# Narrow attention scores from upper and lower float16 parts, with keys staged by GpSimd

### Which function is being tuned?

```python
kv_c = kv @ W_kvc                      # (4, 512, 128)
q_c = q @ W_dq                         # q = layernorm(x), (4, 512, 192)
q_nope = (q_c @ W_uq).reshape(b, lq, H, HD).transpose(0, 2, 1, 3)      # H = 16, HD = 128
q_rope = _rope((q_c @ W_qr).reshape(b, lq, H, R).transpose(0, 2, 1, 3), lq)   # R = 64
k_nope = (kv_c @ W_uk).reshape(b, lk, H, HD)
v = (kv_c @ W_uv).reshape(b, lk, H, HD)
k_rope = _rope(kv_c @ W_kr, lk)
scores = (einsum('bhqd,bkhd->bhqk', q_nope, k_nope) + einsum('bhqr,bkr->bhqk', q_rope, k_rope)) * scale
good = (k_ids <= qs) & (k_ids >= qs - 8)
attn = softmax(where(good, scores, -1e30), axis=-1)
x = x + einsum('bhqk,bkhd->bqhd', attn, v).reshape(b, lq, H * HD) @ W_o
x = x + ffn(layernorm(x))              # gate, value and output products with ternary weights
```

### What does the change do?

In the narrow branch the queries `ql`, `qrt` and the keys are held as upper and lower float16 parts, and each float32 score product becomes three float16 products (upper with upper, upper with lower, lower with a scaled upper). GpSimd makes the upper and the scaled parts of the next tile's keys, VectorE the lower ones and a copy into place. GpSimd rounds the rotated queries to float16; VectorE subtracts to get the lower parts of both kinds of queries. The subtraction that makes the lower part of the probabilities goes from VectorE to GpSimd. The rotary part of `project` goes ahead of the latent part, the keys are turned as two float16 parts, and a few scale factors are worked out once (`score_factors`).

```diff
+LOW = 4096.0
...
+        halves = win[:, 0:2 * LK].bitcast(F16)
+        keys, staged = halves[:, 0:9 * NARROW], halves[:, 9 * NARROW:18 * NARROW]
+        kk, st_kk = (k[:, 0:3 * NARROW].rearrange("p (s k) -> p s k", s=3) for k in (keys, staged))
+        kr3, st_kr = (k[:, 3 * NARROW:].rearrange("p (s n k) -> p s n k", s=3, n=2) for k in (keys, staged))
+        factors = sb("factors", [P, 18])
+        um, iu, w1, w2, qsc, lsc, nkn, sexp, nsexp, i34, u1i, nk12, pk12 = (factors[:, n:n + 1] for n in range(13))
+        rk, rk4 = factors[:, 14:16], factors[:, 16:18]
...
+        q16 = [q[:, :, :].rearrange("p h n -> p (h n)").bitcast(F16).rearrange("p (s h n) -> p s h n", s=2, h=GH) for q in ql]
+        qr16 = [q[:, :, :].rearrange("p h n -> p (h n)").bitcast(F16).rearrange("p (s h n) -> p s h n", s=2, h=GH // 2) for q in qrt]
...
+                    if W == 1:
+                        for n in range(2):
+                            mm = nc.tensor.transpose(ps_prep[0:KB, 0:P].bitcast(F16)[:, n * P:(n + 1) * P], kk[:, n, :], identh[:, :])
+                    else:
+                        for w in range(W):
+                            mm = nc.tensor.transpose(ps_prep[:, w * P:(w + 1) * P], kwin[:, w * P:(w + 1) * P], identf[:, :])
                     mm.then_inc(S["kt_done"], 1)
...
                 def project(i, g):
...
                     pe.wait_ge(S["qc_ready"], i + 1)
+                    wait(pe, S["rope_ab"], G)
+                    for j in range(GH // 2):
+                        c = g * GH // 2 + j
+                        o = ps_qb[:, j * P:(j + 1) * P]
+                        for w, q in ((0, 0), (0, 1), (1, 0)):
+                            nc.tensor.matmul(o, qr1[:, w, c, :], qcs[:, 0, q, :], start=(w + q == 0), stop=False)
+                        nc.tensor.matmul(o, qr2h[:, c, :], qcs[:, 1, 1, :], start=False, stop=False)
+                        mm = nc.tensor.matmul(o, qr2l[:, c % 4, :], qcs[:, 1 + c // 4, 0, :], start=False, stop=True)
+                    mm.then_inc(S["qr_done"], 1)
...
                     wait(pe, S["ql_ready"], G)
...
-                    wait(pe, S["rope_ab"], G)
-                    for j in range(GH // 2):
...
                 def scores(i, u):
...
                     if u == 0:
                         pe.wait_ge(S["win_ready"], i + 1)
+                        if W == 1:
+                            pe.wait_ge(S["keys_in"], i + 1)
                     bk = ps_s[u % 2]
                     nc.tensor.matmul(bk[:, 0:HU * KW], identb[:, :], mask[:, :].unsqueeze(1).to_broadcast([P, HU, KW]),
                                      start=True, stop=False)
-                    pair = min(2, HU)
                     for j in range(HU):
                         hh = s * HU + j
-                        nc.tensor.matmul(bk[:, j * KW:(j + 1) * KW], ql[g % 2][:, hh, :], kwin[:, :], start=False, stop=False)
-                        if j % pair == pair - 1:
-                            mm = nc.tensor.matmul(bk[:, (j + 1 - pair) * KW:(j + 1) * KW], qrt[g % 2][:, hh // 2, :],
-                                                  krz[:, hh % 2 + 1 - pair:hh % 2 + 1, :], start=False, stop=(j == HU - 1))
+                        o = bk[:, j * KW:(j + 1) * KW]
+                        if W > 1:
+                            nc.tensor.matmul(o, ql[g % 2][:, hh, :], kwin[:, :], start=False, stop=False)
+                            mm = nc.tensor.matmul(o, qrt[g % 2][:, hh // 2, :], krz[:, hh % 2, :], start=False, stop=(j == HU - 1))
+                            continue
+                        for q, k in ((0, 0), (0, 1), (1, 2)):
+                            nc.tensor.matmul(o, q16[g % 2][:, q, hh, :], kk[:, k, :], start=False, stop=False)
+                        if j % 2:
+                            for q, k in ((0, 0), (0, 1), (1, 2)):
+                                mm = nc.tensor.matmul(bk[:, (j - 1) * KW:(j + 1) * KW], qr16[g % 2][:, q, hh // 2, :],
+                                                      kr3[:, k, :, :], start=False, stop=(j == HU - 1 and q == 1))
                     mm.then_inc(S["sc_done"], 1)
...
                 def keys_out(i):
                     act.wait_ge(S["kt_done"], i + 1)
                     wait(act, S["pv_done"], i * NU)
-                    nc.scalar.activation(kvwin[:, 0, :, :], ps_prep[0:KB, 0:W * P].rearrange("p (w n) -> p w n", w=W),
-                                         ACT.Identity, scale=up[0:KB, 4:5]).then_inc(S["kv_hi"], 1)
+                    if W == 1:
+                        nc.scalar.copy(kvwin[:, :, 0, :], ps_prep[0:KB, 0:P].bitcast(F16).rearrange("p (s n) -> p s n", s=2)).then_inc(S["kv_ready"], 1)
+                    else:
+                        nc.scalar.activation(kvwin[:, 0, :, :], ps_prep[:, 0:W * P].rearrange("p (w n) -> p w n", w=W),
+                                             ACT.Identity, scale=up[:, 4:5]).then_inc(S["kv_hi"], 1)
 
                 def ql_out(i, g):
                     G = i * NG + g
                     act.wait_ge(S["ql_done"], G + 1)
                     wait(act, S["sc_done"], (G - 1) * W)
-                    nc.scalar.activation(ql[g % 2][:, :, :], ps_qa[:, :].rearrange("p (h n) -> p h n", h=GH),
-                                         ACT.Identity, scale=undo[:, 1:2]).then_inc(S["ql_ready"], 1)
+                    latent = ps_qa[:, :].rearrange("p (h n) -> p h n", h=GH)
+                    if W > 1:
+                        nc.scalar.activation(ql[g % 2][:, :, :], latent, ACT.Identity, scale=undo[:, 1:2]).then_inc(S["ql_ready"], 1)
+                        return
+                    nc.scalar.activation(q16[g % 2][:, 0, :, :], latent, ACT.Identity, scale=qsc).then_inc(S["lat_hi"], 1)
...
-                                                           scale=SCALE, bias=nm[u % 2][:, j:j + 1], accum_out=sm[u % 2][:, j:j + 1])
+                                                           scale=sexp, bias=nm[u % 2][:, j:j + 1], accum_out=sm[u % 2][:, j:j + 1])
...
                 def rope_add(i, g):
                     G = i * NG + g
                     pool.wait_ge(S["rope_ab"], G + 1)
+                    if W == 1:
+                        nc.gpsimd.tensor_tensor(tA[:, :, :], tA[:, :, :], tB[:, :, :], ALU.add).then_inc(S["rope_sum"], 1)
+                        pool.wait_ge(S["rope_sum"], G + 1)
+                        wait(pool, S["sc_done"], G - 1)
+                        nc.gpsimd.tensor_tensor(qr16[g % 2][:, 0, :, :], tA[:, :, :], pk12.unsqueeze(2).to_broadcast([P, GH // 2, P]),
+                                                ALU.mult).then_inc(S["rope_hi"], 1)
+                        return
                     wait(pool, S["sc_done"], (G - 1) * W)
                     nc.gpsimd.tensor_tensor(qrt[g % 2][:, :, :], tA[:, :, :], tB[:, :, :], ALU.add).then_inc(S["qr_ready"], 1)
+
+                def stage_keys(i):
+
+                    off = pool.value_load(off_i[0:1, bass.ds(i, 1)], min_val=0, max_val=TOK - NARROW)
+                    wait(pool, S["keys_in"], i)
+                    nc.gpsimd.tensor_tensor(st_kk[:, 0, :], kv_cT[:, bass.ds(off, NARROW)], up[:, 4:5].to_broadcast([P, NARROW]),
+                                            ALU.mult).then_inc(S["key_hi"], 1)
+                    nc.gpsimd.tensor_tensor(st_kr[:, 0, :, :], kropeT[:, bass.ds(off, NARROW)].unsqueeze(1).to_broadcast([P, 2, NARROW]),
+                                            rk.unsqueeze(2).to_broadcast([P, 2, NARROW]), ALU.mult).then_inc(S["key_hi"], 1)
+                    pool.wait_ge(S["key_hi"], 2 * i + 2)
+                    nc.gpsimd.tensor_tensor(st_kk[:, 2, :], st_kk[:, 0, :], nkn.to_broadcast([P, NARROW]), ALU.mult).then_inc(S["key_third"], 1)
+                    nc.gpsimd.tensor_tensor(st_kr[:, 2, :, :], st_kr[:, 0, :, :], nk12.unsqueeze(1).to_broadcast([P, 2, NARROW]),
+                                            ALU.mult).then_inc(S["key_third"], 1)
...
+                            pool.wait_ge(S["p_hi"], U + 1)
+                            nc.gpsimd.tensor_tensor(psplit[:, 1, :].rearrange("p (j k) -> p j k", j=HU)[:, :, 0:KW], p3,
+                                                    psplit[:, 0, :].rearrange("p (j k) -> p j k", j=HU)[:, :, 0:KW], ALU.subtract).then_inc(S["p_split"], 1)
...
+                        if W == 1 and u == 1 and not last:
+                            stage_keys(i + 1)
+
+                if W == 1:
+                    pool.wait_ge(S["score_scale"], 1)
+                    pool.wait_ge(S["qr_parts"], 1)
+                    stage_keys(0)
...
+            def score_factors():
+
+                tt, ts = nc.vector.tensor_tensor, nc.vector.tensor_scalar
...
+                ts(qsc, w1, 1.0 / LOW, None, ALU.mult)
+                ts(nkn, w1, -1.0 / LOW, None, ALU.mult)
+                ts(lsc, u1i, LOW, None, ALU.mult)
+                stepped(ts(sexp, i34, SCALE * LOW, 1e-25, ALU.mult, ALU.max))
```

(111 more changed lines are left out.)

### What did one profiled run look like?

How to read it: one execution, slowest core, us unless ns; L and a number is a source line. 1 busy time by engine, 2 the same in 40 slices (tenths; PEclk the granted TensorE clock), 3 DMA queues, 4 the chain that set the end, 5 groups by cost and what they waited for, 6 DMA issues and landing times.

```text
span 791.5 us, 16756 instructions
## 1 busy us (share of the span) xinstructions
PE 725.3 (92%) x5633; PEld 469.3 (59%) x5658; DVE 503.3 (64%) x1293; ACT 470.8 (59%) x1145; POOL 220.0 (28%) x377
## 2 busy tenths in 40 slices
PE   3865979999999999899999999999879999999994
PEld 1343467677777777687677777776534444444442
DVE  6666755566566556665566556557467777777752
ACT  0655555665665565466776676686645656666562
POOL 2053023232232233123232232132212334333231
PEclk9985899999999999999999999999999999999998
DMA  9976014424424324423424324424200000000000
GB/s 305 357 229 188 2 34 113 113 56 120 112 46 126 109 44 126 119 35 114 116 51 123 110 47 126 113 39 120 54 0 15 27 13 27 13 27 27 13 27 27
DMA packets 89428, 68.54 MB, mean 87 GB/s; under 512 B 71729, under 2 KB 74929, under 8 KB 89265
## 3 DMA queue, kind: packets, MB, share of 16 engines
q1 hardware_dynamic: 86064, 57.63, 26.7%
q0 software_dynamic: 3328, 10.49, 4.4%
HBM read 47.08 MB, written 4.19 MB: 65 GB/s over the span
## 4 chain that ended last, share of the span: by engine, by line
PE 77%; DVE 6%; issue 5%; ACT 4%; DMA 3%; POOL 2%; SPq 2%; DVEq 1%; another core or an unknown queue 0%; ACTq 0%; POOLq 0%
PE bank L529 18%; PE bank L606 14%; PE bank L624 7%; PE bank L476 5%; PE bank L518 5%; PE bank L505 5%; PE bank L507 4%; PE bank L411 3%; PE bank L485 2%; PE bank L450 2%; PE bank L477 2%; PE bank L478 2%; PE bank L615 2%; DMA vo<-in_ctxT 1%; PE bank L601 1%
## 5 line engine op out<-in xcount | busy, mean ns | idle before, releaser
L529 PE MATMUL bank<-vo,win 128*128 128x512 f16 x768 | 176.2, 379 | 3.9 <-DVE win L1296 3.9
L974 POOL TENSOR_TENSOR qrt<-tA,tB 128x256 f32<-128x256 f32 x64 | 46.4, 725 | 357.3 <-DVE tB L1289 357.3
L799 ACT ACTIVATE pr_all<-bank,nm 128x96 f32<-128x96 f32 x256 | 83.8, 339 | 103.2 <-DVE nm L1323 103.2
L529 PEld LDWEIGHTS bank<-vo,win 128*128 128x128 f16 x768 | 73.0, 98 | 80.8 <-DVE win L1296 5.2
L1308 DVE TENSOR_TENSOR psplit<-pr_all,psplit 128x384 f16<-128x384 f32 x64 | 35.7, 558 | 130.2 <-ACT psplit L774 130.2
L606 PE MATMUL bank<-tern,xnT 128*128 128x512 bf16 x495 | 113.6, 380 | 1.7 <-issue 1.1
L606 PEld LDWEIGHTS bank<-tern,xnT 128*128 128x128 bf16 x512 | 47.5, 98 | 60.1 <-issue 7.3
L476 PE MATMUL bank<-qcs,projw 128*128 128x128 f16 x768 | 75.3, 220 | 4.1 <-DVE qcs L1206 4.1
L505 PEld LDWEIGHTS bank<-win,ql 128*128 128x128 f32 x512 | 74.8, 193 | 5.6
L505 PE MATMUL bank<-win,ql 128*128 128x96 f32 x512 | 75.1, 270 | 0.0
L1447 DVE SCALAR_TENSOR_TENSOR vo<-bank,small,vo 128x512 f32<-128x512 f32 x64 | 47.9, 750 | 39.4 <-PE bank L606 34.4
(11 more groups left out here) (213 smaller groups left out, 1440.7 us busy)
## 6 DMA issues: line engine op xcount, KB each, us to landing
stage<-in_gate SPq DMA_DIRECT2D x16, 512.0 KB, 4.0
stage<-in_val SPq DMA_DIRECT2D x16, 512.0 KB, 4.8
stage<-in_outw SPq DMA_DIRECT2D x16, 512.0 KB, 5.8
vo<-in_ctxT SPq DMA_DIRECT2D x4, 1024.0 KB, 10.5
tern<-in_wo SPq DMA_DIRECT2D x1, 4096.0 KB, 24.7
stage<-in_uqT SPq DMA_DIRECT2D x1, 1536.0 KB, 14.5
x_all<-in_itok SPq DMA_DIRECT2D x1, 1024.0 KB, 5.2
pt_sb<-psplit SPq DMA_TRANSPOSE x64, 3.1
```

Of the source, the lines that this page charges most:

```text
L529: mm = nc.tensor.matmul(ps_out[:, :], ol[u % 2][:, q, j, :], vo[:, h, w, :], start=(h + w + q == 0), stop=(h == H - 1 and w == 1))
L799: ins = nc.scalar.activation(pr[u % 2][:, j * KW:(j + 1) * KW], ps_s[u % 2][:, j * KW:(j + 1) * KW], ACT.Exp, scale=SCALE, bias=nm[u % 2][ ...
```

### What were the times without the change?

| | |
|---|---|
| median of 3 runs | 791.52 us (789.7 to 793.0) |
| the profiled execution's own time | 793.33 us, span of its profile 791.5 us |
| TensorE (PE) busy | 725.3 us, 92% of the span |
| TensorE weight loads (PEld) | 469.3 us |
| VectorE (DVE) busy | 503.3 us, 64% |
| ScalarE (ACT) busy | 470.8 us, 59% |
| GpSimd (POOL) busy | 220.0 us, 28% |
| chain that ended last, by engine | PE 77%, DVE 6%, issue 5%, ACT 4%, DMA 3%, POOL 2% |

### What was predicted before the run?

The prediction took TensorE to set the time, as long as the other engines keep up. Its terms, 26 us saved less 3 for setup and 2 for waits, gave 21 us less: 770 us, range 756 to 786.

### Faster or slower?

The kernel now needs 1.2% less time.

The changed kernel took 783.23 us (median of 4 runs, 782.4 to 784.04), the kernel before 792.0 us in the same comparison: a ratio of 0.9882 (95% interval 0.9847 to 0.9918), 8.8 us or 1.2% faster. The forecast was 770 us.

What follows compares the result with a forecast made beforehand.

Steps and rivals of the forecast that it cites:

- What bounds the kernel: 64 rounds from about 125 to 560 us: TensorE sets the time, busy 173.11 of 175 us; what leaves its queue shortens the run.
- TensorE's saving: Score products: a pair of heads falls from 0.77 us to 0.59 or 0.50, 23 to 34 us in 64 rounds.
- The step that failed: Other engines beside TensorE: they lie near the path but should fit, with 2 us for waits here and there.
- The chain of the rotated queries: GpSimd's addition starts about 1.1 us earlier, ahead of a second GpSimd pass of some 0.73 us and a VectorE subtraction.
- The way to the other side: Rotated queries or GpSimd's probabilities' subtraction end 0.6 us late every round: 38 us on top, about 804 us; slower 0.11.
- Setup: Ahead of the rounds: small added VectorE steps and a longer first round, an estimate of 2 to 4 us.

### Why was the prediction right in its direction and wrong in its size?

**Direction and range.** Faster was forecast, 770 us with 756 to 786; it was 783.23 us against 792.0, inside the range. The gain was 8.8 us and not 21. That it was still inside is in part luck: two errors worked against each other, 9 us too little for what TensorE saves and 22 us too little for its waits.

**What bounds the kernel.** Said: TensorE alone, so what leaves its queue shortens the run. That held before the change, when TensorE was busy 173.11 of 175 us, and was no longer true once a part of the scores was gone (167.45 of 175 us).

**TensorE's saving.** Said: 23 to 34 us, taken as 26. Measured: a pair of heads went from 0.77 to 0.50 us, 34.6 us in 64 rounds, the upper bound. A float16 product of 96 columns costs in proportion to its columns (0.25 us for six), not as much as one of 128. The mechanism was right, this term was too small.

**The step that failed.** Said: the other engines lie near the path but fit, and 2 us go to waits here and there. Measured: 24 us, 1.48 us in each of 16 tiles. This is the main cause of the outcome: TensorE gave back two thirds of what it saved, waiting for VectorE's in-order queue at two places. At one, the next tile's compressed queries (the input of its projections; 0.66 us a tile), VectorE's subtraction stood behind another for which it had to wait; moving it ahead of that one, and nothing else, took the kernel to 773.93 us. At the other, the lower parts of the next round's queries (0.82 us a tile), VectorE's two new passes came 0.2 to 0.4 us too late for the next scores; leaving them out as well took it to 764.55 us, with 2.6 us of that ahead of the second round. Leaving them out alone gave 778.44 us, as the first place then took up what the second gave. The place of the first was in the profile before the change: TensorE already waited 0.28 us there, in the fourth round of a tile. A wait that is already there has no slack: here that step got 0.66 us longer, more than the 0.54 us that the scores in it saved.

**The chain of the rotated queries.** Said: GpSimd's addition starts 1.1 us earlier as the rotary products come first, which pays for a second GpSimd pass and a VectorE subtraction. Measured from the mask product that begins a tile's first round, the addition starts 3.59 us in (301.32 after 297.73) where it started 5.22 us in (308.64 after 303.42): 1.6 us earlier, of which 0.54 are the shorter scores. In the third round it starts only 0.4 us earlier (medians 4.53 and 4.96). What was left out is VectorE's queue: in that first round GpSimd has the rounded queries ready at 302.73 and VectorE's subtraction starts at 303.63, behind the statistics of the next tile and the latent queries' lower part. Only GpSimd's own times were added up, and VectorE's other work in that place was not.

**Passes that got slower.** Not foreseen: 46 of 63 passes for the rotated queries' lower part took 0.83 us on average, beside GpSimd work, where one by itself takes 0.42. In the fourth round, where the pass took 1.03 us, the 0.6 us more is above the 0.36 us that TensorE lost there. In the third the pass took 0.63 us, 0.21 more, where TensorE lost 0.18; in the first it took 0.42, so the 0.28 us lost there are the order of the queue alone. No run takes this sharing away by itself, so whether the third and fourth rounds' 0.54 us a tile would be gone without it is read from the trace and not shown.

The Trainium skill, page "SBUF — State Buffer", section "Who interferes with whom", states that a VectorE instruction with two inputs in SBUF contends with a GpSimd instruction that reads SBUF, and that one with at most one SBUF input, outside the 2-port perf modes, does not. The trace agrees for two passes: the one with both inputs in SBUF goes from 0.42 to 1.03 us, the one that reads PSUM and SBUF stays at 0.69.

**Exponentials.** Not foreseen: with the scale read from memory one took 427 ns where it took 339, 0.35 us a round, which the prediction left out. With a constant scale again, in the exponentials and in VectorE's negated maximum, the kernel took 775.85 us, 7.4 us less; about 4 us of that lie between the first scores and the last, so this is a smaller part of the 24 us.

**The way to the other side.** Said: the probabilities' subtraction on GpSimd, or the rotated queries, end 0.6 us too late in each round, 804 us. (With the 3 us of the setup, which that sum left out, it is 807.) The first half had no effect: with that subtraction back on VectorE the kernel took 784.88 us. The second half came true in part, at 0.18 to 0.36 us in three of four rounds.

**Setup.** Said: 2 to 4 us longer. Measured: the program's second round begins 1.1 us later (105.60 us for 104.52), 0.7 of them ahead of the first scores. In four kernels with the same setup the first scores began between 97.36 and 100.46 us, so a difference of this size is not shown to come from the change. The rounds also begin at 98.57 us before the change, not at about 125 as said, on which no term of the sum hangs.

### What carries over to other kernels?

When a change takes time from the engine that bounds a stage, add up the in-order queue of each other engine up to the point where the bounding engine next needs it, round by round, and list every wait that is already there: such a place has no slack, and here it lost all of the saving ahead of it although VectorE was busy 82% of the stretch (143 of 175 us). Two waits in a row hide each other: with the first removed alone, 0.41 of its 1.11 us came back at the second; with the second removed alone, the first grew by 0.41 us. With both removed a third showed, 0.70 us a tile, so the kernel times do not tell what each is worth. A subtraction whose result is needed later should not stand in a queue ahead of one that the bounding engine needs.

### What did the runs show of the hardware?

- A VectorE pass of 256 elements with both inputs in SBUF took 0.42 us alone and 1.03 us when a GpSimd pass had begun 0.08 us earlier; passes that read PSUM kept their time. Others were stretched beside GpSimd too: the norm (512 float32 elements, SBUF to SBUF) from 0.54 to 1.06 us, the lower part of the rotary keys (96 float16 elements, two inputs in SBUF) from 0.31 to 0.66 us.
- Exponentials of 96 columns took 339 ns with a constant scale and 427 ns with the scale read from memory, beside a bias read from memory in both. The Trainium skill, page "ScalarE: Activation LUTs", section "What ACT_TABLE_LOAD costs", gives about 93 ns for each such operand; the measured 88 ns agree.
- Float16 products with 128 x 128 stationary operands, each with a load of its own, followed each other at 42 ns for 96 columns (six in 0.25 us), 56 ns for 128 and 83 ns for 192 (three in 0.25 us).
